# One core, attention beside a dense mixture of experts: four score banks in the last blocks, copies moved from ScalarE to VectorE, the last batch handled in halves

### Which function is being tuned?

```python
xn = layernorm(x)                                # x: 8 x 256 x 128
# attention: 16 heads of 8, rotary position embedding on q and k
scores = einsum('bhtd,bhsd->bhts', q, k) / sqrt(8)
probs = softmax(scores, axis=-1)
attn = einsum('bhts,bhsd->bhtd', probs, v)
a = attn @ Wout + bout
# feed forward: a sigmoid router picks 2 of 16 experts, and a shared one
hg, hu = xn @ experts_wg, xn @ experts_wu        # 16 experts of 64
all_outputs = (silu(hg) * hu) @ experts_wd
f = xn + shared(xn) + sum(weights * all_outputs[chosen])
out = x + a + f
```

### What was edited?

Four things are altered in the last blocks, and nothing ahead of block 28. In blocks 30 and 31 the scores of all four heads are issued at the head of the block, before `attend` of the block before, and they go round four banks (`S2` and the two banks of the maxima, `S1`, which are not written after the last maxima); a head waits for the exponentials of the head four before. In block 28 VectorE makes the copy of `PV` for batch 6. VectorE rounds the last three hidden chunks (33 to 35). For batch 7 VectorE copies the first half of `PV` when `attend` of block 29 is done; a new use of the bank `FB` (`T1b`, block 31) transposes that half, and VectorE divides it; behind the last `attend` only the second half is copied (by ScalarE), transposed and divided.

```diff
--- before.py
+++ after.py
@@ -55,6 +55,7 @@
     "G5": {0: -6, 1: -2, 2: 7, 3: 15},
     "G6": {0: -5, 1: 2, 2: 9, 3: 17},
     "T2": {0: 6, 1: 10, 2: 14, 3: 18, 4: 22, 5: 26, 6: 30, 7: 33},
+    "T1b": {7: 31},
     "O2": {0: 11, 1: 19, 2: 27, 3: 32},
 }
 
@@ -67,6 +68,9 @@
 RESIDUAL_BLOCK = (1, 8, 22, 23)
 SCRATCH_BLOCK = {2: 0, 3: 3, 4: 8, 5: 11, 6: 17, 7: 20}
 ROUTE_AHEAD = 1
+NO_MAXIMA = NBLK - LEAD
+FOUR_BANKS = NBLK - 2
+LAST_ROUNDINGS = NO_MAXIMA + CHLEAD - 1
 ROUTE_FIRST = (0, 0, 3, 3, 3, 3, 3)
 ROUTE_START = (4, 1, 1)
 
@@ -232,13 +236,17 @@
         spare_rope_ready, spare_rope_read = sem("spare_rope_ready"), sem("spare_rope_read")
         md_ready = sem("md_ready")
         s1_ready, s1_read, s2_ready, exp_done = sem("s1_ready"), sem("s1_read"), sem("s2_ready"), sem("exp_done")
-        pv_done, pv_copied = sem("pv_done"), sem("pv_copied")
+        pv_done, pv_copied, pv_half_copied = sem("pv_done"), sem("pv_copied"), sem("pv_half_copied")
         fa_ready, fa_read, fb_ready, fb_read = sem("fa_ready"), sem("fa_read"), sem("fb_ready"), sem("fb_read")
         th_ready, gu_weighted, hid_hi_ready, hid_ready = sem("th_ready"), sem("gu_weighted"), sem("hid_hi_ready"), sem("hid_ready")
         down_done, y_copied, o_ready, out_done = sem("down_done"), sem("y_copied"), sem("o_ready"), sem("out_done")
         wtok_ready, wd_done, wbc_ld = sem("wtok_ready"), sem("wd_done"), [sem(f"wbc_ld{c}") for c in range(E // 2)]
         dve_step, pool_step = sem("dve_step"), sem("pool_step")
         block = ctx.enter_context(nc.Block())
+
+        def exp_bank(head):
+            banks = S2 + S1 if head >= NQ * FOUR_BANKS else S2
+            return banks[head % len(banks)]
 
         def chunk_group(n):
             return n // NCH, n % NCH
@@ -419,7 +427,7 @@
                     pe.wait_ge(pv_copied, g + 1)
                     take_a((kind, g))
                     for t in range(SB):
-                        for hg in range(2):
+                        for hg in range(2) if g < B - 1 else (1,):
                             at = (2 * t + hg) * P
                             last = nc.tensor.transpose(FA[:, at:at + P], pv_sb[:, hg, t * P:(t + 1) * P], ident_sb[:])
                     last.then_inc(fa_ready, 1)
@@ -460,6 +468,12 @@
                     take_b((kind, g))
                     nc.tensor.transpose(FB[0:NTB * E, 0:P], wtok[:].rearrange("p t e -> p (t e)"),
                                         ident_sb[:]).then_inc(fb_ready, 1)
+                elif kind == "T1b":
+                    pe.wait_ge(pv_half_copied, 1)
+                    take_b((kind, g))
+                    for t in range(SB):
+                        last = nc.tensor.transpose(FB[:, 2 * t * P:(2 * t + 1) * P], pv_sb[:, 0, t * P:(t + 1) * P], ident_sb[:])
+                    last.then_inc(fb_ready, 1)
                 elif kind == "T2":
                     pe.wait_ge(fa_read, A_USE["T1", g] + 1)
                     take_b((kind, g))
@@ -502,10 +516,15 @@
                     if q == 0:
                         pe.wait_ge(ld_kones, 32)
                         pe.wait_ge(spare_rope_read, 4)
-                if head >= 2:
-                    pe.wait_ge(exp_done, head - 1)
+                if head < NQ * FOUR_BANKS + 2:
+                    if head >= 2:
+                        pe.wait_ge(exp_done, head - 1)
+                elif head < NQ * FOUR_BANKS + 4:
+                    pe.wait_ge(s1_read, len(S_USE))
+                else:
+                    pe.wait_ge(exp_done, head - 3)
                 for s in range(SB):
-                    last = nc.tensor.matmul(S2[head % 2][:, s * T:(s + 1) * T],
+                    last = nc.tensor.matmul(exp_bank(head)[:, s * T:(s + 1) * T],
                                             k_hat[0:KALL, slot, pair, r, s * P:(s + 1) * P],
                                             q_hat[0:KALL, slot, pair, :], start=True, stop=True)
                 last.then_inc(s2_ready, 1)
@@ -519,6 +538,8 @@
                         pe.wait_ge(fa_read, A_USE["G4a", b // GB] + 1)
                     if b:
                         pe.wait_ge(pv_copied, b)
+                if q == NBLK - 2:
+                    pe.wait_ge(pv_half_copied, 1)
                 pe.wait_ge(exp_done, NQ * (q + 1))
                 for s in range(SB):
                     for j in range(NQ):
@@ -595,6 +616,9 @@
             fill_b("G4b", 0)
             for blk in range(FIRST, LAST + 1):
                 n, q = blk + CHLEAD, blk + LEAD
+                if FOUR_BANKS <= blk < NBLK:
+                    for i in range(NQ):
+                        exp_scores(blk, i)
                 for i in range(NQ):
                     if i == 1 and 0 <= blk - 1 < NBLK:
                         attend(blk - 1)
@@ -606,7 +630,7 @@
                     if i == 3:
                         for kind, g in late_a(blk):
                             fill_a(kind, g)
-                    if 0 <= blk < NBLK:
+                    if 0 <= blk < FOUR_BANKS:
                         exp_scores(blk, i)
                     if 0 <= q < NBLK:
                         max_scores(q, i)
@@ -705,7 +729,7 @@
                 act.wait_ge(s2_ready, head + 1)
                 if head >= 2 * NQ and head % NQ == 0:
                     act.wait_ge(pv_done, head // NQ - 1)
-                nc.scalar.activation(probs[:, head % (2 * NQ), :], S2[head % 2][:], ACT.Exp,
+                nc.scalar.activation(probs[:, head % (2 * NQ), :], exp_bank(head)[:], ACT.Exp,
                                      scale=SCALE).then_inc(exp_done, 1)
 
             for blk in range(FIRST, LAST + 1):
@@ -723,12 +747,16 @@
                             read_a(kind, g)
                     if 0 <= blk < NBLK:
                         exponentials(blk * NQ + i)
-                    if i == 1 and blk >= 1 and blk % QB == 0:
+                    if i == 1 and 1 <= blk < NO_MAXIMA and blk % QB == 0:
                         b = blk // QB - 1
                         act.wait_ge(pv_done, QB * (b + 1))
                         if b:
                             act.wait_ge(fa_ready, A_USE["T1", b - 1] + 1)
                         nc.scalar.activation(pv_sb[:].rearrange("p a t -> p (a t)"), PV[:], ACT.Copy).then_inc(pv_copied, 1)
+                    if i == 1 and blk == NBLK:
+                        act.wait_ge(pv_done, NBLK)
+                        act.wait_ge(pv_half_copied, 1)
+                        nc.scalar.activation(pv_sb[:, 1, :], PV[:, T:], ACT.Copy).then_inc(pv_copied, 1)
                     if i == 1:
                         for kind, g in early_b(blk):
                             read_b(kind, g)
@@ -738,7 +766,7 @@
                         v = S2[0][:].rearrange("p (t a r d) -> p t a r d", t=NTB, r=2, d=D)
                         nc.scalar.activation(vx[:, 0, :, 0, :, 0:D], v[:, :, :, 0, :], ACT.Copy)
                         nc.scalar.activation(vx[:, 0, :, 1, :, 2 * D:3 * D], v[:, :, :, 1, :], ACT.Copy).then_inc(spare_v_read, 1)
-                    if i == 2 and 0 <= n - 1 < NCHUNKS:
+                    if i == 2 and 0 <= n - 1 < LAST_ROUNDINGS:
 
                         rows = I if (n - 1) % NCH == 0 else P
                         act.wait_ge(gu_weighted, n)
@@ -870,6 +898,9 @@
                         dve.wait_ge(o_ready, G)
                     dve.wait_ge(fa_ready, A_USE[kind, g] + 1)
                     nc.vector.tensor_tensor(into, into, FA[:, first * P:end * P], ALU.add).then_inc(fa_read, 1)
+                elif kind == "T1" and g == B - 1:
+                    dve.wait_ge(fa_ready, A_USE[kind, g] + 1)
+                    attention_half(FA, 1).then_inc(fa_read, 1)
                 elif kind == "T1":
                     dve.wait_ge(fa_ready, A_USE[kind, g] + 1)
                     both = FA[:].rearrange("p (u a k) -> p u a k", u=2 * SB, k=2 * D)
@@ -881,7 +912,26 @@
                                             rden[:].unsqueeze(3).broadcast_to([P, 2 * SB, 2 * NQ, D]),
                                             ALU.mult).then_inc(fa_read, 1)
 
+            def attention_half(bank, hg):
+
+                both = bank[:].rearrange("p (t u a k) -> p t u a k", t=SB, u=2, k=2 * D)[:, :, hg]
+                rden_half = rden[:].rearrange("p (t u) a -> p t u a", u=2)[:, :, hg]
+                after(nc.vector.reciprocal(rden_half, both[:, :, :, D]))
+                attn_half = attn[:].rearrange("p t (u a d) -> p t u a d", u=2, d=D)[:, :, hg]
+                return nc.vector.tensor_tensor(attn_half, both[:, :, :, 0:D],
+                                               rden_half.unsqueeze(3).broadcast_to([P, SB, 2 * NQ, D]), ALU.mult)
+
+            def round_hidden(m):
+
+                dve.wait_ge(gu_weighted, m + 1)
+                dve.wait_ge(down_done, m - 1)
+                nc.vector.tensor_copy(hid_hi[:, m % 2, :], gu[:, m % 2, :]).then_inc(hid_hi_ready, 1)
+
             def read_b(kind, g):
+                if kind == "T1b":
```

(13 more changed lines are left out.)

### What does the profiler show before the change?

How to read it: one execution, slowest core, us unless ns; L and a number is a source line. 1 busy time by engine, 2 the same in 40 slices (tenths; PEclk the granted TensorE clock), 3 DMA queues, 4 the chain that set the end, 5 groups by cost and what they waited for, 6 DMA issues and landing times.

```text
span 244.4 us, 4849 instructions
## 1 busy us (share of the span) xinstructions
PE 213.9 (88%) x1612; PEld 141.5 (58%) x1612; DVE 186.1 (76%) x400; ACT 141.7 (58%) x266; POOL 173.8 (71%) x254
## 2 busy tenths in 40 slices
PE   0484966888998999999989999999999999999972
PEld 0353634455665666677665667766766667675641
DVE  5897966589989787999975878998688878874301
ACT  2475122234766756666565675666576767667761
POOL 9195679999973848988839487879885864658522
PEclk9997697799999999999999999999999999999999
DMA  6924435612150454220763242305325550120101
GB/s 226 374 42 127 122 102 166 193 49 60 52 182 17 133 169 136 91 61 16 207 196 113 95 104 67 85 27 185 127 64 172 154 152 27 66 77 14 45 3 43
DMA packets 35953, 26.53 MB, mean 109 GB/s; under 512 B 4236, under 2 KB 30156, under 8 KB 35916
## 3 DMA queue, kind: packets, MB, share of 16 engines
q1 hardware_dynamic: 35224, 25.30, 34.2%
q10 hardware_dynamic: 704, 0.92, 1.1%
HBM read 18.53 MB, written 7.47 MB: 106 GB/s over the span
## 4 chain that ended last, share of the span: by engine, by line
PE 60%; DVE 14%; POOL 12%; issue 5%; DMA 4%; ACT 3%; SPq 1%; POOLq 0%; DVEq 0%; ACTq 0%
PE PV L525 10%; PE S2b L508 6%; PE S2a L508 4%; PE S1a L493 4%; PE S1b L493 4%; PE Y L377 3%; POOL hid_lo L1076 3%; PE FB L377 3%; DVE mx L951 3%; PE FB L379 3%; PE FB L378 3%; PE Y L378 3%; PE Y L379 3%; PE FA L378 3%; PE FA L379 3%
## 5 line engine op out<-in xcount | busy, mean ns | idle before, releaser
L1076 POOL TENSOR_TENSOR hid_lo<-gu,hid_hi 128x512 fp32r<-128x512 f32 (+1 forms) x36 | 46.3, 1286 | 26.7 <-ACT hid_hi L747 26.7
L708 ACT ACTIVATE probs<-S2b 128x512 f32<-128x512 f32 x64 | 38.2, 597 | 29.4 <-PE S2b L508 29.3
L951 DVE TENSOR_REDUCE mx<-S1b 128x2 f32<-128x512 f32 x63 | 43.1, 684 | 11.1 <-PE S1b L493 11.0
L951 DVE TENSOR_REDUCE mx<-S1a 128x2 f32<-128x512 f32 x65 | 44.4, 683 | 5.5 <-PE S1a L493 5.5
L708 ACT ACTIVATE probs<-S2a 128x512 f32<-128x512 f32 x64 | 38.4, 600 | 13.3 <-PE S2a L508 11.3
L1060 POOL TENSOR_TENSOR gu<-gu,wbc 128x512 f32<-128x512 f32 x32 | 40.9, 1278 | 5.3 <-DVE gu L938 4.3
L525 PE MATMUL PV<-probs,vx 128*32 128x256 f32 x512 | 35.0, 384 | 1.6 <-ACT probs L708 1.6
L747 ACT ACTIVATE hid_hi<-gu 128x512 fp32r<-128x512 f32 (+1 forms) x36 | 22.7, 632 | 21.7 <-POOL gu L1060 19.9
L960 DVE SCALAR_TENSOR_TENSOR th<-th,FA 128x512 f32<-128x512 f32 (+1 forms) x36 | 24.6, 683 | 10.8 <-ACT th L720 10.1
L720 ACT ACTIVATE th<-FA 128x512 f32<-128x512 f32 (+1 forms) x36 | 21.5, 597 | 14.7 <-PE FA L379 14.5
L938 DVE TENSOR_TENSOR gu<-FB,th 128x512 f32<-128x512 f32 (+1 forms) x36 | 24.6, 683 | 3.2 <-PE FB L379 3.0
(11 more groups left out here) (165 smaller groups left out, 437.6 us busy)
## 6 DMA issues: line engine op xcount, KB each, us to landing
wbc<-route_w SPq DMA_DIRECT2D x64, 128.0 KB, 2.9
q_hat<-q_parts SPq DMA_DIRECT2D x32, 96.0 KB, 2.6
k_hat<-k_parts SPq DMA_DIRECT2D x32, 96.0 KB, 2.6
k_parts<-parts SPq DMA_DIRECT2D x8, 192.0 KB, 2.1
q_parts<-parts SPq DMA_DIRECT2D x8, 192.0 KB, 2.2
x_sb<-in_x SPq DMA_DIRECT2D x4, 256.0 KB, 4.1
q_parts<-parts SPq DMA_DIRECT2D x8, 128.0 KB, 2.1
k_parts<-parts SPq DMA_DIRECT2D x8, 128.0 KB, 2.1
```

The costliest lines, as they stand in the source:

```text
L708: nc.scalar.activation(probs[:, head % (2 * NQ), :], S2[head % 2][:], ACT.Exp, scale=SCALE).then_inc(exp_done, 1)
L951: nc.vector.tensor_reduce(mx[:, (q // QB) % 2, (q // 2) % 2, :, q % 2, i], S1[use % 2][:].rearrange("p (t s) -> p t s", t=SB), axis=AX.X, ...
L1076: nc.gpsimd.tensor_tensor(hid_lo[0:rows, m % 2, :], gu[0:rows, m % 2, :], hid_hi[0:rows, m % 2, :].bitcast(f32), ALU.subtract).then_inc(hi ...
```

### What were the times without the change?

| | before |
|---|---|
| median of 3 runs (lowest to highest) | 246.58 us (245.68 to 247.69) |
| profiled execution: its time, its span | 246.25 us, 244.4 us |
| TensorE busy, share of the span | 213.9 us, 88% |
| VectorE busy | 186.1 us, 76% |
| ScalarE busy | 141.7 us, 58% |
| GpSimd busy | 173.8 us, 71% |
| TensorE busy from 225 to 230 / 230 to 235 / 235 to 240 / 240 to 244.4 us | 5.00 / 4.22 / 3.28 / 1.06 us |
| VectorE busy in the same stretches | 2.44 / 0.00 / 1.20 / 0.42 us |
| ScalarE busy in the same stretches | 3.71 / 3.60 / 2.75 / 0.47 us |

### Did it help?

The edit saved 0.76% of the run time.

The changed kernel takes 244.00 us (median of 11 runs), the kernel before 245.89 us (11 runs beside them); the ratio is 0.9924, with a 95% interval of 0.9901 to 0.9947. That is 1.9 us or 0.76% faster (1.3 to 2.4 us).

What follows compares the result with a forecast made beforehand. TensorE was taken to bound the kernel to about 230 us, then to alternate with ScalarE in the last 14 us; 1.0 us before the last product plus 0.55 behind gave 1.6 off 246.58: 245.0 us, between 243.7 and 246.5.

Steps and rivals of the forecast that it cites:

- The score pairs ahead delay block 30: Block 30: four score pairs ahead start the product at 229.03 about 0.65 us later; the next still starts close to 232.90.
- The last product no longer waits: Between the last two products: TensorE itself sets the last one's start, some 2.65 us instead of 3.66, 1.0 us earlier.
- Two terms: Parts of the 2.65 us before the last product: 1.07 for the product, about 0.45 for the new transposes.
- The step that missed: Up to about 230 us: copies and three roundings moved to VectorE take nothing off by themselves, since ScalarE has slack.
- Behind the last product: After the last product: copy 0.61 to about 0.47, transposes 0.67 to about 0.45, division perhaps 0.2 less; together 0.55 us.
- The way to the slower side: Block 30's 0.65 us delay reaches the last product, new transposes take the remaining gain: 247.2 us; chance of slower 0.04.

### Why was the prediction right, and where a step of it missed?

The main cause of the gain is that TensorE gets the scores of the last block ahead of the product of block 30 (the product of a block is its sixteen multiplications of probabilities and values into `PV`), so that it no longer waits for an exponential before the last product, that of block 31. With only this part of the change (the scores of blocks 30 and 31 issued ahead, in four banks) the last product started 14.83 us after the product of block 27 instead of 15.60, and the stretch from the product of block 27 to the end of the last addition fell from 21.22 to 20.45 us: 0.77 of the 1.78 us by which the whole change shortens it. With only the copies and roundings moved to VectorE the stretch was 20.77 us, 0.45 less. With both it was 19.93 us, and handling the last batch in halves then gave the last 0.49 us (19.44). Each of these is from one profile; where two kernels have the same code, such parts agree within 0.02 us.

The measured gain of the whole program is 1.9 us (ratio 0.9924, 0.9901 to 0.9947). 1.6 us off 246.58 was forecast, 245.0; measured were 244.0 and, for the kernel before beside it, 245.89. So of the 1.0 us between forecast and measured time 0.7 is the lower time of the kernel before, and 0.3 the larger gain.

- **The score pairs ahead delay block 30, but the delay ends there.** The forecast was that the product of block 29 starts about 0.65 us later and that of block 30 as before. It was so: 8.66 us after the product of block 27 instead of 8.01, and 11.96 instead of 11.94. What cancels most of the delay is the rounding of the last chunk, which ScalarE no longer makes between the third and the fourth exponential. With the copy of batch 6 and the roundings given back to ScalarE it stood there again, 0.52 us on the chain; the product of block 30 started at 12.48 us, and the end came 0.52 us later. One piece the forecast left unsaid: the last score pair of block 31 stands ahead of the product of block 30 and waits for the bank that the fourth exponential frees. That exponential ends at 232.08 us, the pair starts at 232.13 and the product at 232.45. With one head a step, as before, and the rest of the change kept, the product of block 30 started at 11.57 us: the new order costs 0.39 us here and wins 1.37 before the last product (2.52 us between the two instead of 3.89).
- **The last product no longer waits.** The forecast was 2.65 us between the last two products, against 3.66 before; it was 2.52 (232.45 to 234.97), all of it TensorE's work. Two terms were too large: for the product 1.07 us was taken and 1.00 stands on the chain, for the new transposes 0.45 was taken and 0.37 stands there. Without the halves, and so without these transposes, the last product starts only 0.17 us earlier. TensorE takes 0.1 to 0.2 us longer over the work that follows one of these products (the first down product took 0.43 us instead of 0.23 on the chain when it came directly behind), and the transposes take that over.
- **Two more banks alone give nothing.** With four banks but one head a step, and the rest of the change kept, the last product started at 15.46 us and the stretch was 20.42 us, as with two banks and one head a step (15.46 and 20.41). Two more banks help nothing where the scores of the last head stand behind the down product and the projection in TensorE's order. That the new order would do with two banks was not run. The rows speak against it: with two banks the last score pair of block 31 would have to wait for the second exponential of that block, which ends at 233.05 us in the changed kernel, 0.60 us after the product of block 30 has started behind that pair; this is an estimate from these rows. The Trainium skill, "Perfetto Trace Analysis", section Matmuls, advises to rotate independent groups of matmuls through different banks so that the reading of one overlaps the next. The runs here agree only with a condition: without the new order, two more banks changed the stretch by 0.01 us.
- **The step that missed: that the copies and roundings moved to VectorE take nothing off the end by themselves, as TensorE is dense up to 230 us.** With only these moved, the product of block 29 started at 8.01 us as before, that of block 30 at 11.48 instead of 11.94, the last one at 15.14 instead of 15.60, and the end came 0.45 us earlier. The error was to look at the stretch before 230 us, where two of the three roundings and the copy lie; the third rounding is at 231.72 us in the kernel before, between the third and the fourth exponential of block 30, and TensorE then waits 0.61 us for the fourth. The forecast used this rounding to make good the delay of block 30 but did not count it as a gain of its own, and the sum came out nearly right because within the whole change it does just that. ScalarE's timeline of the kernel before shows it (start us, us, engine, line, operation):

```profile
231.25 0.60 ACT L708 ACTIVATE probs<-S2a 128x512 f32<-128x512 f32 x1
231.72 0.64 ACT L747 ACTIVATE hid_hi<-gu 128x512 fp32r<-128x512 f32 x1
232.24 0.61 ACT L708 ACTIVATE probs<-S2b 128x512 f32<-128x512 f32 x1
```

- **Behind the last product** 0.55 us was forecast and 0.66 measured (3.35 us before, 2.69 after, to the second transpose). The half copy takes 0.39 us, not 0.47, and is off the chain: TensorE spends 0.59 us on the transposes of the feed-forward output meanwhile, and its next weight load waits only the last 0.16 us for the copy. So a shorter copy on the chain, as the forecast had it, is not what happened there. The two transposes take 0.37 us instead of 0.67, the division 0.57 instead of 0.80.
- **The way to the slower side did not come.** A delay of 0.65 us handed on to the end was priced at 247.2 us. Even with only the scores ahead in four banks, where the product of block 30 started 0.55 us later than before (12.49 us), the last one started 0.77 us earlier, because the four exponentials of the last block follow each other without waiting for scores.

### What carries over to other kernels?

Near the end of a kernel, where two engines take turns, write down the in-order list of the one that waits and ask what can be issued before the instruction that blocks it; extra buffers are worth something only if the issue moves with them. Judge each of several copies moved to another engine by where that one stands, not by the stretch in which most of them stand. An added piece of work on the bounding engine is to be priced by the difference of two chains, since it can take over a cost that its successor paid.

### What did the runs show of the hardware?

VectorE rounds 128 x 512 values from SBUF to SBUF in 0.43 us, where ScalarE took 0.63; from PSUM the same size takes VectorE 0.68 us, where ScalarE took 0.59. The Trainium skill, "VectorE: DVE Perf Modes", section Why PSUM operands drop a tier, says that VectorE's fast mode for 32-bit data needs two SBUF read ports and that PSUM has one; the two durations of this trace, 0.43 and 0.68 us, agree. So of the two kinds of copy that were moved, the rounding is cheaper on VectorE and the copy of the whole bank is not.

In the changed kernel TensorE's weight loads stand idle for 0.41 us behind each of the last five products of probabilities and values, put down to issue, and the next work takes 0.1 to 0.2 us more on the chain (two score matmuls 0.33 us instead of 0.22, two transposes 0.37 instead of the 0.22 that they took behind other work in the old order, and a down product 0.43 instead of 0.23 where the last batch was not halved). The product uses four column groups of 32. The Trainium skill, "TensorEngine Tiling (Array Packing)", section Key Properties, says that a change of the tiling mode drains TensorE; the 0.41 us would fit that, but no run here isolates it.

In the eight profiles the product of block 27 starts between 220.44 and 223.05 us, although the code ahead of it is the same in the seven changed kernels and does the same in the kernel before. The granted clock of TensorE differs in the stretch from 20 to 60 us, as these lines of the windows show (stretch, its length, then each engine's busy us, and behind them the granted clock as a share of full speed, DMA share, GB/s); first the changed kernel, which is at 220.49, then four banks with one head a step, at 223.05:

```profile
20.00:40.00 20.00, 13.64 (x56) 8.48 (x56) 14.51 (x41) 6.44 (x13) 15.59 (x26) 0.83 0.46 134
40.00:60.00 20.00, 14.46 (x81) 9.24 (x82) 16.91 (x42) 6.02 (x13) 18.31 (x31) 1.00 0.38 106
```

```profile
20.00:40.00 20.00, 13.95 (x56) 8.49 (x56) 14.85 (x41) 6.48 (x13) 15.78 (x26) 0.83 0.45 129
40.00:60.00 20.00, 15.49 (x73) 9.71 (x73) 14.82 (x36) 6.09 (x12) 18.31 (x31) 0.83 0.35 106
```

A clock between 0.5 and 1.00 here is a mean of stretches at 1.2 and at 2.4 GHz. Whether the clock moves the start is not shown: the kernel before and the one with only the scores ahead in four banks both had 0.74 and 0.91 in these stretches, and are at 220.96 and 221.86 us. What moves it stays open. It is why parts of a few tenths of a microsecond were read from the stretch behind the product of block 27 and not from whole times.
